# A second layer of sixteen batches laid out as one flow of rounds over five stages, with the causal zeros of the probabilities written by GpSimd

## The chip, the core and the metric

The kernel runs on one core of a Trainium2 chip. The metric is device time in microseconds (us), from start to end of one execution. The engines are TensorE (PE, with its weight loads as PEld), VectorE (DVE), ScalarE (ACT), GpSimd (POOL) and SyncE (SP), which here only issues DMAs. Each engine works through its own instructions in program order and waits on semaphores for the others.

## What is computed

Two layers follow each other over x of 16 batches x 512 rows x 128.

1. The first layer is an attention with a running memory over segments of 32 rows, 16 heads of 64. The change leaves its computation alone.
2. The second layer does, for each batch, a gated feed-forward, an attention, and a second feed-forward:

```python
# feed-forward m of batch b, expert e = b % 8 (m is 0 before the attention, 1 after it)
xl = layernorm(X) ; a = z + xl' @ attn_w + attn_b          # z: X normalised once, xl twice
h  = gelu(a @ w1[e] + b1[e]) ; y = h @ w2[e] + b2[e]
X  = X + gelu(y @ next_w + next_b)
# attention, 16 heads of 8, 512 rows
q, k, v = split(normalised(X) @ w_qkv) ; q, k = rope(q), rope(k)
S  = where(row >= column, q @ k.T / sqrt(8), -inf)
X  = X + (softmax(S) @ v) @ w_proj + b_proj
```

q and k are each split into three bf16 parts so that one bf16 product over 48 rows gives an almost exact score; three more rows carry the row maximum, also in bf16 parts. So the scores are made twice: once with rows as output partitions to find each row's maximum, and once transposed, with the negative maximum added by the product itself, ready for the exponential.

## The kernel before

**First layer** (`attn_a_layer`, lines 28 to 661): 64 tiles of 128 rows, written as rounds in which each engine works on tiles of up to five different ages, in a hardware loop. PE reads the memory with `read_memory` (L533) in pieces of 64 rows x 32 columns of its array, and updates it (L587) in pieces of 32 x 64.

**Second layer** (`mlp_attn_mlp_layers`, lines 680 to 1491): `batches` (L852) does the first feed-forward of batch 0 and part of batch 1's, then `iteration` for batches 0 to 15, fourteen of them in a hardware loop, then the second feed-forward of batch 15. All batches of X (L691) stay in SBUF. All constants and the first weights are loaded by the SP block at L878 to L913, which starts when the first layer has ended.

Inside one `iteration` the attention of batch i passes through its steps in order: rope, split into bf16 parts (`part_1` to `part_3`), transposes (L1353) with copies to QT (odd heads by DVE L1073, even heads by ACT L1244) and KT (DVE L1069), 27 `maximum` items (PE L1385, masks L1388, DVE L1081), `shift` (L1098, L1248, a DMA each), 48 `scores` items (PE L1429, masks L1432, exponential by ACT L1254), value products `pv` (L1408), `gather`, output projection, `add` (L1115). The two feed-forwards of the neighbour batches are put between these steps: the second one of batch i-1 and the first one of batch i+1. The last 10 maximum items are put between the first 10 scores items.

Q is kept as 16 heads on 128 partitions: a head's 64 rows in one half, zeros in the other, and the K of two heads fills both halves. So each score product uses all 128 rows of the array for one head. For each diagonal 128x128 block a further product of the identity with a mask of -1e30 is added into the same PSUM bank (L1388 in the maximum pass, L1432 in the scores pass; four blocks a head in each).

ScalarE keeps one set of function tables at a time. `gelu_table` (L1209) brings in the one for Gelu at the start of an iteration, and the first exponential brings in the other.

GpSimd has little in this layer: the layer-norm scales (L1156 to L1161, L1171, L1173), the adds into X (L1165) and the bias (L1176).

Of the kernel before, what the change touches and what calls it, by code (L numbers as in the profile page):

```python
# [12 lines left out]
P = 128  # L13
# [14 lines left out]
def attn_a_layer(nc, x, w_qkv, w_out, ln_g, ln_b, mem_beta, rope_cos, rope_sin, seg_mask, ident, x1):  # L28
# [9 lines left out]
    with ctx:  # L38
# [140 lines left out]
        def _(sp):  # L179
# [500 lines left out]
def mlp_attn_mlp_layers(nc, x1, w_qkv, w_proj, b_proj, ln_g, ln_b, attn_w, attn_b, w1, b1, w2, b2,  # L680
# [3 lines left out]
    with ctx:  # L684
# [6 lines left out]
        X = sb("b_x", [P, B, NC, D])  # L691

# [13 lines left out]
        idb = sb("b_idb", [P, P], BF16)  # L706
        maskf = sb("b_maskf", [P, 2, P])
        maskb = sb("b_maskb", [P, 2, P], BF16)
        warm = sb("b_warm", [P, 1])
        half = sb("b_half", [P, NC])  # L710

        w1s = sb("b_w1", [P, 2, DFF])
        w2s = sb("b_w2", [P, 2, NF, D])
        fst = sb("b_fst", [P, NC, 6])
# [18 lines left out]
        r1 = sb("b_r1", [P, NC, 2, HB, DB])  # L733
        r2 = sb("b_r2", [P, NC, 2, HB, DB])
        st = sb("b_st", [P, NC, 2, HB, HROW], BF16)
        QT = sb("b_QT", [P, HB, N], BF16)
        KT = sb("b_KT", [P, HB // 2, N], BF16)
        va = sb("b_va", [P, NC, HB, VC])
# [4 lines left out]
        PT = sb("b_PT", [P, 2, HG, 1280])  # L743
        oTs = sb("b_oTs", [P, NHG, N])
        rec = sb("b_rec", [P, NC, HB])
# [4 lines left out]
        s_const, s_x, s_set, s_fill, s_cT, s_cols = (sem(n) for n in ("const", "x", "set", "fill", "cT", "cols"))  # L750

        s_w = [sem("w0"), sem("w1")]
        s_fst, s_fmv, s_frs, s_z, s_xl = (sem(n) for n in ("fst", "fmv", "frs", "z", "xl"))
        s_xlT, s_xlTc, s_xa, s_xac = (sem(n) for n in ("xlT", "xlTc", "xa", "xac"))
        s_h, s_hc = sem("h"), sem("hc")
        s_yT, s_yTc, s_fo, s_pre, s_foc, s_fx = (sem(n) for n in ("yT", "yTc", "fo", "pre", "foc", "fx"))

        s_ast, s_amv, s_ars, s_xn, s_xnT, s_xnTc = (sem(n) for n in ("ast", "amv", "ars", "xn", "xnT", "xnTc"))
        s_qkv, s_va, s_rp, s_rs, s_p1, s_r1, s_p2, s_r2, s_p3, s_p3a = (sem(n) for n in ("qkv", "va", "rp", "rs", "p1", "r1", "p2", "r2", "p3", "p3a"))
        s_kT, s_kTc, s_qT, s_qTe, s_qTo = (sem(n) for n in ("kT", "kTc", "qT", "qTe", "qTo"))  # L760
        s_S, s_Sc = sem("S"), sem("Sc")
        s_nm, s_m3, s_mT, s_mTc, s_mq = (sem(n) for n in ("nm", "m3", "mT", "mTc", "mq"))
# [23 lines left out]
        def iteration(mlp, attn, i, first, second, nxt):  # L786
# [14 lines left out]
            if second is not None:  # L801
                attn("add", i - 1)
# [747 lines left out]
```

## Time and profile before

| | us |
|---|---|
| median of 3 runs | 2779.32 (2775.32 to 2784.14) |
| the profiled execution | 2777.32 |
| its span, first to last instruction | 2775.5 |

| share of the span | PE | PEld | DVE | ACT | POOL |
|---|---|---|---|---|---|
| busy | 90% | 59% | 69% | 58% | 38% |

The mean granted TensorE clock is 0.977 of 2.4 GHz. The page cuts the span into 40 equal slices; GpSimd's digit is 5 or 6 up to the slice where the first layer ends and 1 after it. DMA moves 17 GB/s on average. A record of a matmul is its start and a modelled end, so that matmul records overlap, and a busy PE counts tails of the pipeline in which nothing new starts. The distance between starts tells what a matmul really takes of the engine.

### The profile page before, as it was taken

The page shows a single profiled execution, that of the slowest core. Times are in us where ns is not written, and L with a number is a line of the kernel's source. Part 1 is how long each engine was busy: PE and PEld are TensorE (multiplying, and loading weights), DVE is VectorE, ACT ScalarE, POOL GpSimd, SP SyncE. Part 2 cuts the span into 40 slices and gives each one's busy share as a digit, 9 for nine tenths or more (in the row PEclk, how much of TensorE's full clock was granted, in tenths as well). Part 3 has the DMA queues.
Part 4 walks back from the last instruction along what each step waited for, and adds up shares of the span by engine and source line. Part 5 has one row for each costly group of instructions (what it writes and reads, how often), then busy time and mean ns, then how long its engine had stood idle before and what let it go on. Part 6 is the DMA issues. An engine that isn't in the chain of part 4 may idle for free. (4 is left out here: it accounts for less than half of the span.)

```text
span 2775.5 us, 101964 instructions
## 1 busy us (share of the span) xinstructions
PE 2502.9 (90%) x44225; PEld 1640.7 (59%) x44225; DVE 1908.7 (69%) x3466; ACT 1600.1 (58%) x2243; POOL 1058.0 (38%) x728
## 2 busy tenths in 40 slices
PE   6999999999999899999984899999999999999977
PEld 4767777667677667677762455555555555455543
DVE  5777777777777767777753667676666666776752
ACT  5656666566666556666632556555566555655544
POOL 5665666556566556565631011111111111111100
PEclk9999999999999999999986999999999999999998
DMA  1000000000000000000003000000000000000000
GB/s 46 13 12 12 14 12 12 13 12 13 13 13 12 13 12 12 12 13 14 9 6 96 9 21 20 20 15 20 12 20 20 20 12 20 20 20 16 20 5 9
DMA packets 66957, 47.09 MB, mean 17 GB/s; under 512 B 7675, under 2 KB 60454, under 8 KB 66598
## 3 DMA queue, kind: packets, MB, share of 16 engines
q1 hardware_dynamic: 66598, 41.69, 5.3%
q8 instruction: 300, 4.92, 0.7%
q14 instruction: 59, 0.48, 0.1%
HBM read 32.50 MB, written 8.39 MB: 15 GB/s over the span
## 5 line engine op out<-in xcount | busy, mean ns | idle before, releaser
L1081 DVE TENSOR_REDUCE b_nm<-b_ps 128x2 f32<-128x1024 f32 (+6 forms) x432 | 394.3, 943 | 50.3 <-PE b_ps L1388 45.3
L1254 ACT ACTIVATE b_PT<-b_ps 128x512 f32<-128x512 f32 (+1 forms) x768 | 351.4, 530 | 68.6 <-PE b_ps L1432 67.3
L509 PE MATMUL a_ps<-a_wqkv,a_xnT 128*128 128x512 f32 x768 | 380.7, 619 | 2.3 <-issue 1.7
L382 POOL TENSOR_TENSOR a_rc<-a_rc,a_rn 128x1024 f32<-128x1024 f32 x128 | 304.2, 2377 | 31.7 <-DVE a_rn L286 31.7
L339 DVE TENSOR_TENSOR a_mem<-a_ps,a_mem 128x1040 f32<-128x1040 f32 x128 | 158.9, 1241 | 184.8 <-PE a_ps L587 184.8
L1385 PE MATMUL b_ps<-b_KT,b_QT 128*128 128x512 bf16 (+3 forms) x1024 | 229.5, 304 | 36.4 <-DVE b_nm L1081 19.3
L1429 PE MATMUL b_ps<-b_QT,b_KT 128*128 128x512 bf16 (+3 forms) x1024 | 242.1, 306 | 20.3 <-DVE b_nm L1081 13.3
L533 PE MATMUL a_ps<-a_mem,a_sT 64*32 64x65 f32 x16384 | 213.7, 226 | 27.5 <-issue 23.4
L1165 POOL TENSOR_TENSOR b_x<-b_x,b_fo 128x512 f32 (+1 forms) x32 | 40.5, 1265 | 486.6 <-ACT b_fo L1205 486.6
L533 PEld LDWEIGHTS a_ps<-a_mem,a_sT 64*32 64x32 f32 x16384 | 178.8, 105 | 60.4 <-issue 44.8
L509 PEld LDWEIGHTS a_ps<-a_wqkv,a_xnT 128*128 128x128 f32 x768 | 132.4, 192 | 110.9 <-issue 98.9
L453 ACT ACTIVATE a_kT<-a_ps 64x1024 f32<-64x1024 f32 x128 | 130.3, 1018 | 107.9 <-PE a_ps L497 107.1
L310 DVE STREAM_TRANSPOSE a_pT<-a_pn 32x512 f32<-32x512 f32 x256 | 179.3, 700 | 3.5 <-POOL a_pn L395 0.9
L1429 PEld LDWEIGHTS b_ps<-b_QT,b_KT 128*128 128x128 bf16 x1024 | 87.7, 99 | 149.5 <-ACT b_PT L1254 108.4
L1432 PE MATMUL b_ps<-b_maskb,b_idb 128*128 128x128 bf16 x1024 | 175.6, 221 | 0.0
L1385 PEld LDWEIGHTS b_ps<-b_KT,b_QT 128*128 128x128 bf16 x1024 | 86.7, 98 | 150.4 <-DVE b_nm L1081 77.4
L1388 PE MATMUL b_ps<-b_maskb,b_idb 128*128 128x128 bf16 x1024 | 173.8, 221 | 0.0
L1408 PE MATMUL b_ps<-b_PT,b_va 128*32 128x512 f32 (+3 forms) x2048 | 171.0, 440 | 3.0 <-ACT b_PT L1254 3.0
L281 DVE TENSOR_TENSOR a_rc<-a_ps,a_cos 128x1024 f32<-128x1024 f32 x128 | 156.1, 1219 | 16.0 <-ACT a_sq L435 14.9
L286 DVE TENSOR_TENSOR a_rn<-a_ps,a_sin 128x512 f32<-128x512 f32 x256 | 165.0, 687 | 0.0
L1156 POOL TENSOR_SCALAR b_ft<-b_fmv 128x4 f32<-128x4 f32 x32 | 21.7, 678 | 372.9 <-DVE b_fmv L985 372.9
L403 POOL TENSOR_TENSOR a_u<-a_v,a_prevv 128x1024 f32<-128x1024 f32 x64 | 151.2, 2362 | 24.9 <-PE a_ps L587 24.8
(161 smaller groups left out, 5311.0 us busy)
## 6 DMA issues: line engine op xcount, KB each, us to landing
b_w<-in_L_ffn_w_dram SPq DMA_DIRECT2D x64, 256.0 KB, 3.0
a_xin<-in_L_attn_a_x_dram SPq DMA_DIRECT2D x64, 64.0 KB
a_xres<-in_L_attn_a_x_dram SPq DMA_DIRECT2D x64, 64.0 KB
x_dram<-a_xout SPq DMA_DIRECT2D x64, 64.0 KB
out_dram<-b_x SPq DMA_DIRECT2D x16, 256.0 KB, 2.3
a_wqkv<-in_L_attn_a_w_qkv_dram SPq DMA_DIRECT2D x4, 256.0 KB, 5.6
b_QT<-b_mT SPq DMA_DIRECT2D x64, 12.0 KB
a_wqkv<-in_L_attn_a_w_qkv_dram SPq DMA_DIRECT2D x1, 512.0 KB, 4.6
```

Of the source, the lines that this page charges most:

```text
L286: last = nc.vector.tensor_tensor(every(rn[:, i, :], e), every(src, 1 - e), sn, ALU.mult)
L310: last = nc.vector.transpose(pT[rows, :, rows], pn[rows, :].rearrange("p (h m) -> p h m", m=SEG))
L382: nc.gpsimd.tensor_tensor(r, r, rn[:, i, :], ALU.add).then_inc((s_qr, s_kr)[i], 1)
L509: last = nc.tensor.matmul(ps[:, b0 + j, :], xnT[:], wq[:, c:c + 512], start=True, stop=True)
L533: last = nc.tensor.matmul(ps[toks, b0 + 2 * a + q, j * MC:(j + 1) * MC], sT[dims, i, hp, toks], mem[dims, g, q, b, j, :], start=True, stop ...
L1081: nc.vector.tensor_reduce(nm[:, 0, c, h:h + nh].rearrange("p (b h) -> p b h", b=banks), S, AX.X, ALU.max, negate=True).then_inc(s_Sc, 1)
L1254: nc.scalar.activation(PT[:, h // HG % 2, h % HG, PT_AT[k]:PT_AT[k] + w], ps[:, head_bank(n_), 0:w], ACT.Exp, scale=float(DB) ** -0.5).the ...
L1385: nc.tensor.matmul(ps[:, b0 + b, at:at + w], QT[:, h, cols_of(c)], KT[:, h // 2, 0:w], start=(at == 0), stop=False, skip_group_check=True)
L1388: last = nc.tensor.matmul(ps[:, b0 + b, at + c * P:at + w], idb[:], maskb[:, 0, :], start=False, stop=True, skip_group_check=True)
L1408: last = nc.tensor.matmul(ps[VC * k:VC * (k + 1), 6 + G % 2, j * P:N], va[:, j, G * HG + k, :], PT[:, G % 2, k, KEY_AT[j]:KEY_AT[j] + N - ...
L1429: nc.tensor.matmul(ps[:, head_bank(n_), at:at + w], KT[:, h // 2, cols_of(j)], QT[:, h, j * P:N], start=(m == 0), stop=False, skip_group_c ...
L1432: last = nc.tensor.matmul(ps[:, head_bank(n_), at:at + P], idb[:], maskb[:, 1, :], start=False, stop=True, skip_group_check=True)
```

## The change

Everything that changes is in the second layer, apart from one call. The parts are:

1. **Rounds.** `flow` runs rounds i from -3 to 17, all written out without a hardware loop. A round works on five batches at once, at fixed places of a list for each engine: feed-forward 0 of batch i+2 (`stage(2, ...)`), split and maximum pass of batch i+1, scores of batch i, the last scores and the outputs of batch i-1 with its second feed-forward, and the end of the second feed-forward of batch i-2.
2. **PSUM by a planner's lists.** `RING_ORDER` gives out three pairs of banks in turn to 55 uses a round (22 maximum items, 24 scores items, 4 transposes, 2 projections, 2 shifts and the normalised rows), and PE waits before each use for the reader of the use three before it. Banks 0 and 1 go to the feed-forward and to outputs by `MAIN_ORDER` and `SIDE_ORDER`.
3. **Half rows of the array.** Q is kept like K, two heads on 128 partitions without zeros. A scores item and a maximum item now hold two heads: one product on array rows 0 to 63, one on rows 64 to 127, into two banks. There are 24 exponentials of 2x512 or 2x256 for 48, and 22 maxima for 27.
4. **Masks.** The scores pass has none. In the maximum pass each block's mask is two products of 64 rows, over 128 and over 64 columns, for each head. After the three exponentials of a head pair, GpSimd zeroes the forbidden ones by two `affine_select` (768 and 256 elements a partition), and the value products wait for that.
5. **Copies.** The transposed Q and K are copied whole: two copies by DVE and two by ACT for each batch.
6. **Table loads.** The Gelus of a round stand in five places between exponentials; `gelu_table` is gone.
7. **Memory and loads.** X has 8 slots and each batch is loaded on its own. The constants (now in 26 DMAs) and the weights of the first two feed-forwards are issued inside the first layer, ahead of its last four stores.
8. Smaller: rope in two halves, output copies and `gather` by groups of four heads, v in three slots.

```diff
+        def flow(iteration):
+            for i in range(-AHEAD, B + BEHIND):
+                def stage(ahead, do, *args):
+                    if 0 <= i + ahead < B:
+                        do(i + ahead, *args)
+                iteration(stage, i)
...
+            begin_next(sp)
             for g in range(NG):
                 store((NSEG - 1) * NG + g, g, NSEG - 1)
...
+                for hp, a, at, bank in each:
+                    rows = head_rows(a)
+                    nc.tensor.matmul(ps[:, bank, at:at + w], QT[rows, b % 2, hp, cols_of(c)], KT[rows, b % 2, hp, 0:w],
+                                     start=(at == 0), stop=False, skip_group_check=True)
+                for r in range(2):
+                    for hp, a, at, bank in each:
+                        rows = head_rows(a)
+                        last = nc.tensor.matmul(ps[:, bank, at + c * P + HROW * r:at + w], idh[rows, r, :], maskb[rows, r, HROW * r:],
+                                                start=False, stop=(r == 1), skip_group_check=True)
...
+            def scores(b, n_):
...
+                for m, (j, at, w) in enumerate(T_ITEMS[k]):
+                    for a in range(2):
+                        rows = head_rows(a)
+                        last = nc.tensor.matmul(ps[:, b0 + a, at:at + w], KT[rows, b % 2, hp, cols_of(j)], QT[rows, b % 2, hp, j * P:N],
+                                                start=(m == 0), stop=True, skip_group_check=True)
...
+            def causal_zeros(b, hp):
+                h = 2 * hp % HG
+                firsts = PT[:, hp // 2 % 2, h:h + 2, :].rearrange("p h (k c) -> p h k c", c=BANK)[:, :, :, 0:P]
+                last = PT[:, hp // 2 % 2, h:h + 2, KEY_AT[3]:KEY_AT[3] + P]
+                pool.wait_ge(s_Tc, b * NT_B + (hp + 1) * NTI)
+                pool.nop(nofuse=True)
+                nc.gpsimd.affine_select(firsts, firsts, pattern=[[0, 2], [0, 3], [1, P]], compare_op=ALU.is_ge, fill=0.0,
+                                        base=0, channel_multiplier=-1)
+                nc.gpsimd.affine_select(last, last, pattern=[[0, 2], [1, P]], compare_op=ALU.is_ge, fill=0.0,
+                                        base=0, channel_multiplier=-1).then_inc(s_sel, 1)
...
             def outputs(b, G, j):
                 if j == 0:
+                    wait_bank("pv", b, G)
+                    pe.wait_ge(s_sel, b * HB // 2 + 2 * (G + 1))
...
+                stage(0, probabilities, 6)
+                stage(2, mlp_gelu, 0, 0)
+                stage(2, mlp_gelu, 0, 1)
+                stage(2, mlp_gelu, 0, 2)
+                stage(0, shift, 1)
+                stage(2, mlp_gelu, 0, 3)
+                stage(0, probabilities, 7)
+                stage(-2, mlp_gelu_out, 1)
+                stage(0, probabilities, 8)
```

## Rows read from the trace of the kernel before

**Rows 1.** Busy time by stretch: start:end, length, busy of PE, PEld, DVE, ACT, POOL, PEclk, DMA.
```profile
700.00:1000.00 300.00, 279.77 (x7235) 205.67 (x7237) 216.60 (x358) 181.09 (x199) 180.67 (x107) 0.99 0.04 12
2054.80:2131.70 76.90, 70.56 (x569) 39.65 (x568) 53.54 (x109) 45.44 (x82) 11.60 (x13) 1.00 0.06 18
1460.00:1520.00 60.00, 22.65 (x58) 11.01 (x58) 20.55 (x58) 9.46 (x14) 8.68 (x12) 0.63 0.39 111
2746.00:2776.00 30.00, 14.77 (x34) 6.26 (x34) 4.61 (x18) 6.71 (x9) 3.70 (x5) 0.67 0.03 9
```

**Rows 2.** Lines L1115 and L1209: min/median/max ns, first and last start.
```profile
L1115 DVE TENSOR_TENSOR b_x<-b_ps,b_x x16: 680/682/690, 1594.8 to 2745.8; 128x512 f32 x13, 128x512 f32<-128x512 f32 x3
L1209 ACT ACT_TABLE_LOAD  x15: 1283/1283/1283, 1592.1 to 2668.4; - x15
```

**Rows 3.** Longest waits of PE's weight loads in 2054.8 to 2131.7: total us, times, longest.
```profile
PEld b_ps L1429 <- ACT b_PT L1254: 6.9, 16, 0.8
PEld b_ps L1385 <- DVE b_nm L1081: 4.5, 11, 0.8
```

**Rows 4.** Timeline of PE, one head of scores: start us, us, engine, line, form.
```profile
2107.47 0.39 PE L1429 MATMUL b_ps<-b_QT,b_KT 128*128 128x512 bf16 x1
2107.69 0.22 PE L1432 MATMUL b_ps<-b_maskb,b_idb 128*128 128x128 bf16 x1
...
2108.24 0.38 PE L1429 MATMUL b_ps<-b_QT,b_KT 128*128 128x512 bf16 x1
```

**Rows 5.** Timeline of PE's weight loads in the first layer, tiles of the array.
```profile
1311.39 0.70 PEld L533 LDWEIGHTS a_ps<-a_mem,a_sT 64*32 64x32 f32 x64
...
1316.25 0.78 PEld L587 LDWEIGHTS a_ps<-a_u,a_sk 32*64 32x64 f32 x64 [0.76 <-issue]
```

**Rows 6.** Groups of 2054.8 to 2131.7 by form: count, busy us, mean ns, idle before.
```profile
L1254 ACT ACTIVATE b_PT<-b_ps 128x512 f32<-128x512 f32 x32 | 17.8, 599 | 3.7 <-PE b_ps L1432 3.6
L1081 DVE TENSOR_REDUCE b_nm<-b_ps 128x2 f32<-128x1024 f32 x8 | 9.4, 1219 | 0.6 <-PE b_ps L1388 0.6
L1254 ACT ACTIVATE b_PT<-b_ps 128x256 f32<-128x256 f32 x16 | 6.3, 392 | 0.0
L1081 DVE TENSOR_REDUCE b_nm<-b_ps 128x2 f32<-128x768 f32 x6 | 5.5, 950 | 0.7 <-PE b_ps L1388 0.7
L1073 DVE COPY b_QT<-b_ps 64x2048 bf16<-64x2048 bf16 x2 | 2.4, 1224 | 0.0
```

**Rows 7.** Timeline of ACT in the first layer: start us, us.
```profile
1316.71 1.02 ACT L434 ACTIVATE a_ex<-a_ps 128x1024 f32<-128x1024 f32 x1
```

**Rows 8.** A GpSimd group of the page: count, busy us, mean ns, idle before.
```profile
L382 POOL TENSOR_TENSOR a_rc<-a_rc,a_rn 128x1024 f32<-128x1024 f32 x128 | 304.2, 2377 | 31.7 <-DVE a_rn L286 31.7
```

**Rows 9.** Two GpSimd lines in 1595 to 2590: count, min/median/max ns.
```profile
L1165 POOL TENSOR_TENSOR b_x<-b_x,b_fo x26: 1262/1265/1270, 1610.2 to 2553.1; 128x512 f32 x26
L1156 POOL TENSOR_SCALAR b_ft<-b_fmv x26: 225/708/1192, 1597.4 to 2575.0; 128x4 f32<-128x4 f32 x26
```

**Rows 10.** Timeline between the layers: start us, us, idle before and its releaser.
```profile
1459.60 0.29 DVE L345 TENSOR_TENSOR a_xout<-a_ps,a_xres 128x128 f32<-128x128 f32 x1 [0.74 <-PE a_ps L634]
1462.85 0.42 SPq L880 DMA_DIRECT2D b_x<-x_dram  x1
1471.41 0.86 DVE L980 BATCH_NORM_STATS2 b_fst<-b_x 128x6 f32<-128x128 f32 x4
1488.15 3.78 PE L1321 MATMUL b_ps<-b_xaT,b_w 128*128 128x512 f32 x4 [6.21 <-DMA b_w<-in_L_ffn_w_dram]
1518.92 1.22 DVE L1035 TENSOR_TENSOR b_qc<-b_ps,b_cos 128x1024 f32<-128x1024 f32 x1 [5.32 <-ACT b_va L1220]
```

**Rows 11.** Timeline of the end of the kernel.
```profile
2739.75 1.97 PE L1450 MATMUL b_ps<-b_idf,b_oTs 128*128 128x128 f32 x16 [0.80 <-DVE b_oTs L1102]
2764.18 3.70 PE L1325 MATMUL b_ps<-b_hT,b_w 128*128 128x512 f32 x8
2772.82 0.39 SPq L910 DMA_DIRECT2D out_dram<-b_x  x1
```

More of the change, by code:

```diff
@@ L852, in batches @@
[L852 to L876 removed]
+        AHEAD, BEHIND = 3, 2
@@ new lines, in uses @@
+        def uses(order):
+            return [(kind, i + ahead, k) for i in range(-AHEAD, B + BEHIND) for kind, ahead, k in order if 0 <= i + ahead < B]
+        ring, main, side = uses(RING_ORDER), uses(MAIN_ORDER), uses(SIDE_ORDER)
+        pair_of = {use: 2 + 2 * (n % 3) for n, use in enumerate(ring)}
+        user_before = {use: use_ for users, turns in ((ring, 3), (main, 1), (side, 1)) for use_, use in zip(users, users[turns:])}
+        RUNS = [(m, b) for kind, b, m in main if kind == "rows"]
@@ new lines, in mlp_attn_mlp_layers, with read_out @@
+        run_of = {run: n for n, run in enumerate(RUNS)}
+        def read_out(kind, b, k):
+            if kind == "scores":
+                return s_Tc, b * NT_B + k + 1
+            if kind == "max":
+                return s_Sc[k // NMAX], b * NMAX + k % NMAX + 1
+            if kind == "shift":
+                return s_mTc, b * 2 + k + 1
+            if kind == "norm":
+                return s_xnTc, b + 1
+            if kind == "qkv":
+                return s_rp, b * 2 + k + 1
+            if kind == "split":
+                return s_stc[k], b + 1
+            if kind == "rows":
+                return s_xlTc, run_of[k, b] + 1
+            if kind == "attn":
+                return s_xac, run_of[k, b] + 1
+            if kind == "up":
+                return s_hc, run_of[k // NF, b] * NF + k % NF + 1
+            if kind == "down":
+                return s_yTc, run_of[k, b] + 1
+            if kind == "next":
+                return s_pre, run_of[k, b] + 1
+            if kind == "pv":
+                return s_pvc, b * NHG + k + 1
+            if kind == "gather":
+                return s_gm, b * NHG + k + 1
+            if kind == "output rows":
+                return s_o2Tc, b + 1
+            assert kind == "out"
+            return s_x3, b + 1
@@ L936, in chunks, with iteration @@
+            def iteration(stage, i):
+                stage(5, load_later)
+                stage(-1, reload, 1)
+                stage(0, shift, 1)
+                stage(-2, store)
+                stage(3, reload, 0)
+                stage(1, shift, 0)
+            load(0)
+            load(1)
+            for b in range(2, 4):
+                load(b)
+            flow(iteration)
+            for k in range(2):
+                sp.wait_ge(s_out[k], 16 * (B // 2))
+        CONSTS = 26 * 16
         def chunks(ap):
@@ new lines, in mlp_next, with norm_rows @@
+            def mlp_next(b, m):
+                wait_bank("next", b, m)
+                pe.wait_ge(s_yTc, run_of[m, b] + 1)
+                for c in range(NC):
+                    last = nc.tensor.matmul(ps[:, 0, cols_of(c)], yT[:, cols_of(c)], wn[:], start=True, stop=True)
+                last.then_inc(s_fo, 1)
+            def norm_rows(b):
+                b0 = pair_of["norm", b, 0]
+                wait_bank("norm", b, 0)
+                pe.wait_ge(s_xn, b + 1)
+                for c in range(NC):
+                    last = nc.tensor.transpose(ps[:, b0, cols_of(c)], xn[:, c, :], idf[:])
+                last.then_inc(s_xnT, 1)
```

1146 lines of the change are left out of this document (596 added, 550 removed).

## The prediction

> **What bounds the kernel now.** First the busy time by stretch [rows 1]. In one period of the second layer PE is busy 70.6 of 76.9 us, DVE 53.5, ACT 45.4 and GpSimd 11.6; the clock is full. The period itself comes from the starts of the add that ends each attention: (2745.8 - 1594.8) / 15 = 76.7 us [rows 2]. The time is 1463 us of first layer [rows 10], 57 us from there to batch 0's rope, sixteen batches, and some 30 us of tail. PE bounds a batch, but not alone: the waits of its weight loads show it held by ACT's exponentials (6.9 us a batch) and by DVE's maxima (4.5 us) [rows 3], since the steps of one attention follow each other, and so ACT leads one half of a batch and DVE the other. The reader should see two things there. A busy PE counts tails: from start to start, a score product of 512 columns takes 0.22 us, its mask of 128 columns 0.055, and a whole head 0.77 us [rows 4], although each record is longer; an f32 pass of 512 columns takes about 0.43 (8 passes in 3.70 less one tail of 0.2) [rows 11]. Counted so, by columns, a batch takes of PE: scores and maxima 32 x 0.77 = 24.6, two feed-forwards 19.4, value products 8.5, transposes of the split 3.5, the projection 2.6, the rest 3.8, together about 62 us. The other 15 us of the period are waits and tails. Rounds can take back those, and half rows of the array take from the 62.
>
> **PE after.** A scores item is two heads. In the first layer, products on tiles of 64 rows x 32 columns start 0.70 / 64 = 0.011 us apart [rows 5]; one of 65 columns in f32 lasts 65/512 x 0.43 = 0.055 us alone, so five run at once, while only four column places exist: products on different rows do run together. With that, a pair of heads takes the 0.55 us of one head without masks, plus 0.05 for the second weight load: 8 x 0.6 = 4.8 us for the scores of a batch, for 12.3 before. The maximum pass takes the same 4.8 plus masks. Each of 32 blocks has four products, (128 and 64 columns) x 2. If they overlap by rows, they take 192 columns, 0.08 us; if each costs what a mask costs now, 0.22 us. That is 2.6 to 7.0 us; I take the middle, 4.8, as no row shows 64-row weights of 128 columns in turn. So attention products cost 14.4 us for 24.6: PE falls by 10.2 (8.0 to 12.4) to about 51.5 us. Constants in place of register arithmetic in the waits also take out a few tenths.
>
> **ACT after.** The 48 exponentials are 24.1 us now [rows 6]. A 1024-wide activation takes 1.02 [rows 7] and a 512-wide one 0.60, so 16 x 1.02 + 8 x 0.60 = 21.1, 3.0 less. The two half copies of Q become two whole copies; a copy's time goes by its columns, 2048 as before. But the order has five places where Gelus stand between exponentials (three Gelus and one, an output Gelu, another, two, two), each with a table load on either side: 10 loads a round for 2, at 1.283 us [rows 2] +10.3 us. ACT: 45.4 - 3.0 + 10.3 = 52.7 us. This is where the change costs what it does not show.
>
> **DVE after.** Two half copies of Q go away (-2.4) [rows 6]. The maxima cover the same columns; 14 items of 1024 at 1.22 and 8 of 768 at 0.95 are 24.7 us against some 25.4 by the same durations now [rows 6], -0.7. Rope in halves and the gather in quarters add fixed costs, about +0.8. DVE: 53.5 - 2.3 = 51.2 us.
>
> **GpSimd after.** It gets eight pairs of selects of 768 + 256 elements. No row shows a select. An add of two operands takes 2.377 us for 1024 elements [rows 8], and I take that as the price: 2.4 x 8 = 19, so GpSimd stands at 31 us a round. From below, DVE's 1.2 us for 1024 elements [rows 6] gives 10 us; above, twice the add gives 38 us, 50 us in all. Anywhere in this range it is hidden behind the other engines as long as it stays under the round. Its queue matters more: behind a select wait the layer-norm scales and the adds into X, and a select itself waits behind an add that waits for ACT's output Gelu. The value products of a group follow their last exponential by two or more scores items in PE's list, so a select of 2 us is mostly covered, and a late one costs PE directly.
>
> **The two on one port.** The scale L1156 takes 0.225 us at best and 1.192 at worst, 13 of 26 times, while DVE runs a product of two SBUF operands of 1.19 us; the add L1165, in other neighbourhoods, never varies [rows 9]. So some pairs of instructions exclude each other. Turned round, a DVE instruction of that kind (rope sum, three subtractions, six small copies, about 5.5 us a round in ten instructions) may wait for a running select, at worst 1.8 us. With GpSimd selecting a third of the time I count 1 us a round, 0 to 5. The Trainium skill (SBUF — State Buffer, Summary: rules for kernel authors) says that the second of the two blocks fully while DVE has two SBUF inputs or works in its two-port mode, which speaks against giving GpSimd more work here; by that rule the copies and the row scalings would stand in line too, and the trace agrees for L1156 alone.
>
> **The round.** Three engines stand at 51 to 53 us where one stood at 62. None of them can fill a round alone: each needs the others' results through three pairs of banks. Each pair is used 18 times a round and a use lasts about 0.4 + 1.2 + 0.3 us, 35 us together, so the ring itself has slack. From below, a round can hardly be shorter than 55 (ACT's 52.7 at 96%). From above, PE's busy time of 70.6 less 10.2 is 60.4, and the first layer, which is such a flow of rounds, keeps PE busy 279.8 of 300 us, 93% [rows 1]: 65 us. Some of the tails in the 60.4 vanish when the next product waits ready. I take 61 us.
>
> **The ends.** The first layer ends at 1459.6 and the second starts at 1462.85 in both. Before, the first statistics wait until 1471.4 for the constants, and the first up product waits for weights, idle 6.2 us [rows 10]. Both are loaded earlier now, the 30 more DMAs standing ahead of stores whose data come later: -11 us, so round -2 takes 46 for 57. Round -1 has batch 0's split and most maxima: DVE about 38 us busy, 45 long. Round 0 lacks the second feed-forward and round 14 the first: 52 each. Then the flow drains: round 15 with 21 scores items and a feed-forward, 31; round 16 from the last value products to the last Gelus, 31; round 17, from the down products to the store, 10. In the trace of before 33 us pass from the last gather to the store [rows 11], which rounds 16 and 17 repeat. Together 267 us, and 13 full rounds between: 13 x 61 = 793.
>
> **Sum.** 1463 + 267 + 793 = 2523, and 1.8 us that the profiled execution (2777.3) has beyond its span: 2525 us. The profiled execution is 2.0 below the median of the runs, well inside what is rounded here. Less than 0.3% (8 us) is about what a measurement of this kernel can't tell from no change.
>
> **Rivals.**
> *A, packed rounds.* ACT's floor binds and everything else fits: 55 us a round, the masks at their low price. 2525 - 13 x 6 = 2447. For it: no engine is over 53. Against it: in-order queues and three nearly equal loads. 0.12.
> *B, three engines in each other's way.* The table loads stand in front of exponentials that PE waits for, and the port adds up to 5 us: 67 to 70 us a round, 2603 to 2642. For it: PE waits for ACT's exponentials already [rows 3], and 10 loads are 12.8 us in which no bank is freed. 0.16.
> *C, the half rows don't run together.* Then a pair costs two heads, 1.07 us, and the masks 7.0 us a batch: 17.1 + 7.0 = 24.1, PE stays at 61.5 us; at the share of 90% that rounds allow it needs 68: 2523 + 13 x 7 + 2 = 2616. Against it stand the 0.011 us of [rows 5], though with short products only. 0.07.
> *D, slower than before, by GpSimd.* If a pair of selects costs more than (round - 11.6) / 8, GpSimd sets the round. Since 14 rounds' worth must hold 1312 us less the ends, the kernel gets slower from a round of (2775.5 - 1463 - 267) / 13 = 80.4 us, that is from 8.6 us a pair, 3.6 times the add of the same size. At 10 us: 91.6 us a round and 2523 + 13 x 30.6 = 2921. Nothing in the trace excludes an instruction that no row shows. 0.04.
> The forecast, rounds of 57 to 66 us, has 0.61.
>
> **How the numbers follow.** The forecast's own range is 2473 to 2590. The range of 8 in 10 takes in most of A, B and C: 2440 to 2640. All cases but D are faster by well over 0.3%: faster 0.95, within 0.3% 0.01, slower 0.04.
>
> **What would show it.** Right: adds (the s_x3 step) about 61 us apart in the middle; PE busy some 57 us a round; ten table loads of 1.28 us a round; the pairs of score products starting within 0.06 us of each other; selects of 1 to 2.5 us a pair; DVE 51 us a round. Wrong if the second product of a pair starts when the first ends (C); if GpSimd is busy over 80% (D); if DVE's instructions of two operands are much longer than their 1.2 and 0.7 us (B); if the granted clock falls below 0.9 in the middle, as it does between the layers, where it is 0.63 with PE busy a third of the time [rows 1]. The error that I fear most is the share that in-order queues leave idle: 3 us a round are 39 us of the result.

## The result and the profile after

The changed kernel takes 2557.1 us, median of 4 runs (2553.0 to 2559.7), against 2777.3 (2769.5 to 2784.1) for the kernel before beside it. The ratio is 0.921 with an interval of 0.918 to 0.924, some 220 us less. 2525 was forecast, with a range of 2440 to 2640. The profiled execution is 2559.7 us, its span 2558.0.

First the busy times by stretch of the changed kernel, one stretch of the first layer, one period in the middle, the 60 us between the layers and the end. The columns are those of [rows 1].

```profile
700.00:1000.00 300.00, 282.90 (x7313) 207.66 (x7311) 217.84 (x361) 180.06 (x198) 180.25 (x106) 0.99 0.05 13
...
1955.00:2015.00 60.00, 58.92 (x565) 29.22 (x564) 52.32 (x110) 52.43 (x64) 21.80 (x29) 1.00 0.10 29
...
1480.00:1540.00 60.00, 22.55 (x52) 10.67 (x53) 25.87 (x64) 12.18 (x19) 8.54 (x12) 0.61 0.06 16
2495.00:2558.00 63.00, 41.90 (x224) 18.93 (x224) 10.67 (x30) 27.56 (x34) 10.54 (x16) 0.83 0.03 11
```

The second row answers to the second of [rows 1]: 60.0 us for 76.9, PE busy in 98% of it, ACT up by 7 us, GpSimd up by 10. The next view gives the adds that end each attention, which were 76.7 us apart [rows 2].

```profile
L1115 DVE TENSOR_TENSOR b_x<-b_ps,b_x x16: 680/682/693, 1654.5 to 2527.4; 128x512 f32<-128x512 f32 x16
```

Taken one by one, twelve gaps are 59.8 to 60.2 us, and the last three 58.9, 51.9 and 42.0. So the plan's uniform rounds are 60.0 us long. Next, the groups by form in that period, which answer to [rows 6]. A select on GpSimd is here priced for the first time.

```profile
L1316 ACT ACTIVATE b_PT<-b_ps 128x1024 f32<-128x1024 f32 x16 | 16.1, 1023 | 1.4 <-PE b_ps L1504 1.3
L1316 ACT ACT_TABLE_LOAD x5 | 6.4, 1283 | 0.1
...
L1316 ACT ACTIVATE b_PT<-b_ps 128x512 f32<-128x512 f32 x8 | 4.8, 594 | 0.2 <-PE b_ps L1504 0.2
L1251 ACT ACT_TABLE_LOAD x3 | 3.8, 1283 | 1.3 <-PE b_ps L1421 1.3
...
L1264 ACT ACT_TABLE_LOAD x2 | 2.6, 1283 | 0.9 <-DVE b_pre L1012 0.9
...
L1200 POOL TENSOR_SCALAR_AFFINE_SELECT b_PT<-b_PT 128x768 f32<-128x768 f32 x8 | 9.0, 1119 | 20.9 <-ACT b_PT L1316 20.9
...
L1202 POOL TENSOR_SCALAR_AFFINE_SELECT b_PT<-b_PT 128x256 f32<-128x256 f32 x8 | 3.3, 411 | 0.0
```

Ten table loads, 12.8 us; a pair of selects 1.12 + 0.41 = 1.53 us. The timeline of PE shows two maximum items (start, length, tile of the array), where [rows 4] showed one head of scores.

```profile
1957.68 0.39 PE L1478 MATMUL b_ps<-b_KT,b_QT 64*128 64x512 bf16 x2
1957.90 0.25 PE L1483 MATMUL b_ps<-b_maskb,b_idh 64*128 64x128 bf16 x4
1957.99 0.38 PE L1478 MATMUL b_ps<-b_KT,b_QT 64*128 64x512 bf16 x2
1958.21 0.25 PE L1483 MATMUL b_ps<-b_maskb,b_idh 64*128 64x128 bf16 x4
1958.38 0.70 PE L1421 MATMUL b_ps<-b_xaT,b_w 128*128 128x512 f32 x1
```

Two products of 512 columns, one for each head, take 0.22 us from start to start, what one took before, and the four mask products of a block 0.09 more. The half rows do run side by side.

**Columns against busy time.** Counted as the forecast counts (0.22 us for 512 bf16 columns, 0.43 for an f32 pass of as many), a round holds of PE: scores and maxima 2 x 4.3, masks 2.6, the 36 f32 passes of 512 columns of the feed-forwards 15.4, value products 8.5, split 3.4, projection 2.6, all transposes and narrow products in f32 6.8, shift 0.4: 48.3 us (estimate). PE's busy time is 58.9. The other 11 us are what the experiments had to explain.

**Between the layers.** Timelines of DVE and of PE, the end of the first layer to the first transpose of the second.

```profile
1472.17 0.29 DVE L354 TENSOR_TENSOR a_xout<-a_ps,a_xres 128x128 f32<-128x128 f32 x1 [0.74 <-PE a_ps L643]
...
1478.39 0.87 DVE L972 BATCH_NORM_STATS2 b_fst<-b_x 128x6 f32<-128x128 f32 x4 [2.36 <-DMA b_x<-x_dram]
...
1486.73 5.18 DVE L962 MEMSET b_va<- 128x6144 f32 x1 [1.23 <-issue]
1492.71 3.47 DVE L962 MEMSET b_st<- 128x4096 uint32 x1 [0.80 <-issue]
```
```profile
1497.17 1.09 PE L1401 MATMUL b_ps<-b_idf,b_xl 128*128 128x128 f32 x4 [21.38 <-DVE b_st L967]
```

The normalised rows are written by 1484.8, but PE's list begins with a wait for all of DVE's fills of v and of the split tile, which no product of round -2 needs: 12 us. And the first layer ends 12.6 us later than in [rows 10].

The next views are of DVE and of the stretches from there to the first add. The rope of batch 0, where the plan's round -2 ends, starts 55.4 us after the end of the first layer. From it to the first add are 127.0 us, in which the granted clock is 0.74 in the first half and 0.93 in the second.

```profile
1527.55 0.69 DVE L1040 TENSOR_TENSOR b_qc<-b_ps,b_cos 128x512 f32<-128x512 f32 x1 [3.60 <-ACT b_va L1276]
```
```profile
1527.50:1591.00 63.50, 40.58 (x334) 23.48 (x333) 50.15 (x97) 24.56 (x36) 7.29 (x10) 0.74 0.02 5
1591.00:1654.50 63.50, 55.33 (x567) 29.16 (x564) 50.58 (x101) 42.11 (x52) 18.87 (x26) 0.93 0.08 23
```

### The profile page after: what moved, and what is told of

Same layout as the page of the kernel before. It is cut to its first block and busy times, and to the rows that moved or that the text cites. A ratio compares the mean times of both kernels' runs of the same rounds, so it can differ in the third digit from the quotient of the medians.

```text
span 2558.0 us, 99413 instructions
## 1 busy us (share of the span) xinstructions
PE 2339.4 (91%) x44225; PEld 1488.6 (58%) x44225; DVE 1899.9 (74%) x3499; ACT 1702.1 (67%) x1973; POOL 1216.7 (48%) x984
## 5 line engine op out<-in xcount | busy, mean ns | idle before, releaser
L1080 DVE TENSOR_REDUCE b_nm<-b_ps 128x2 f32<-128x1024 f32 (+2 forms) x352 | 385.5, 1120 | 73.7 <-PE b_ps L1483 72.8
L1316 ACT ACTIVATE b_PT<-b_ps 128x1024 f32<-128x1024 f32 (+1 forms) x384 | 325.0, 881 | 40.1 <-PE b_ps L1504 38.7
L1200 POOL TENSOR_SCALAR_AFFINE_SELECT b_PT<-b_PT 128x768 f32<-128x768 f32 x128 | 137.9, 1077 | 382.2 <-ACT b_PT L1316 382.2
L436 ACT ACTIVATE a_xnT<-a_ps,a_bcol,a_gcol 128x128 f32<-128x128 f32 x64 | 29.3, 458 | 215.6 <-PE a_ps L513 215.6
L478 ACT ACTIVATE a_oT<-a_ps 128x1024 f32<-128x1024 f32 x64 | 66.1, 1033 | 152.8 <-PE a_ps L577 152.8
L384 POOL TENSOR_SCALAR a_vs<-a_mv 128x1 f32<-128x1 f32 x64 | 12.2, 190 | 317.7 <-DVE a_mv L278 317.5
L398 POOL TENSOR_TENSOR a_sq<-a_ex,a_sq 128x1024 f32<-128x1024 f32 x64 | 152.6, 2384 | 13.4 <-ACT a_ex L448 13.4
L404 POOL TENSOR_TENSOR a_pn<-a_pe,a_prs 128x512 f32<-128x512 f32 x64 | 67.4, 1052 | 184.6 <-DVE a_prs L313 184.6
L596 PEld LDWEIGHTS a_ps<-a_u,a_sk 32*64 32x64 f32 x8192 | 102.7, 131 | 89.5 <-issue 89.2
L398 POOL TENSOR_TENSOR a_sk<-a_ex,a_sk 128x1024 f32<-128x1024 f32 x64 | 150.7, 2354 | 0.0
```

What stands on the lines that cost most here:

```text
L398: nc.gpsimd.tensor_tensor(to, ex[:, i, :], to, ALU.add).then_inc((s_sq, s_sk)[i], 1)
L1080: nc.vector.tensor_reduce(nm[:, 0, c, h:h + 2 * np_].rearrange("p (h b) -> p b h", b=2), S, AX.X, ALU.max, negate=True).then_inc(s_Sc[half ...
L1316: nc.scalar.activation(PT[:, G % 2, h:h + 2, PT_AT[k]:PT_AT[k] + w], ps[:, b0:b0 + 2, 0:w], ACT.Exp, scale=float(DB) ** -0.5).then_inc(s_T ...
```

## The experiments

The kernel before, run beside them each time, had a median of 2786.5 us with experiments 1 to 4, 2778.5 with 5 to 8 and 2780.9 with 9 to 12, so times of different groups are compared to some 5 us only. The distances between adds carry the verdicts: the first fourteen of the fifteen are alike to 0.3 us in the two profiles of the changed kernel, the last is 42.0 in one and 44.2 in the other.

**1. The fill waits moved.** Theory: the wait for fills costs what it shows, 12 us once.

```diff
-                if i == -2:
+                if i == -1:
                     pe.wait_ge(s_set, 5)
                     pe.wait_ge(s_fill, 3 + NC)
```

ACT's wait for the same fills moves likewise, to before its first copy of v.

> Only the places of two waits move: TensorE and ScalarE wait for VectorE's memsets before round -1 and before the first copy of v, instead of ahead of all of round -2. In the changed kernel xl of batch 0 was ready at 1484.7 us and the first transpose started at 1497.1, right after the last memset. Theory that these 12 to 13 us are on the path: 2557 - 12.5 = 2544.5 (2542 to 2547). Rival, that the bias add behind the memsets in VectorE's order, or the granted clock, takes the gap back: 2554 or more.

2547.5 us (2543.3 to 2552.5), ratio 0.914 (0.912 to 0.917). The timeline of PE at the same place:

```profile
1484.66 1.09 PE L1401 MATMUL b_ps<-b_idf,b_xl 128*128 128x128 f32 x4 [8.17 <-DVE b_xl L990]
1486.67 1.12 PE L1408 MATMUL b_ps<-b_idf,b_z 128*128 128x128 f32 x4 [0.93 <-ACT b_xlT L1241]
```

The first add comes 170.1 us after the end of the first layer instead of 182.3, and the adds stay 60.0 us apart. Batch 0's rope starts 42.0 us after the end of the first layer for 55.4, and from there the way to the first add is the old one, 128.1 us. The 12 us are shown, and this kernel beats both. Its time is 0.5 us above the range expected.

**2. No table loads.** Gelu replaced by functions of the exponential's table set (the Gelu itself is left out), 12.8 us less of ACT a round.

```diff
-                nc.scalar.activation(hT[:, j, :], ps[:, j % 2, :], ACT.Gelu, ...)
+                nc.scalar.activation(hT[:, j, :], ps[:, j % 2, :], ACT.Identity, ...)
-                nc.scalar.activation(fo[:], pre[:], ACT.Gelu)
+                nc.scalar.activation(fo[:], pre[:], ACT.Copy)
```

> Leaves out Gelu: Identity and Copy stand in its place, at the same length of instruction, so that no table is loaded in the second layer; the output is another. ScalarE loses 10 loads x 1.283 = 12.8 us a round of its 52.4. Theory A, the round of 60.0 us is TensorE's own queue (48 us of columns and some 12 us of starts behind waits), ScalarE only touches it: rounds 58 to 60, time 2527 to 2557. Theory B, the table loads hold the banks and with them TensorE: rounds 55 or less, 2480 or less.

2543.9 us (2538.8 to 2548.3), adds 59.0 us apart. ACT falls by 13 us and the round by 1.0:

```profile
1955.00:2015.00 60.00, 59.43 (x572) 29.70 (x567) 53.34 (x110) 39.51 (x54) 22.27 (x31) 1.00 0.10 29
```

**3. No selects.** The probabilities keep their forbidden values (the causal zeros are left out), and the value products wait for the exponentials.

```diff
-                    pe.wait_ge(s_sel, b * HB // 2 + 2 * (G + 1))
+                    pe.wait_ge(s_Tc, b * NT_B + 2 * NTI * (G + 1))
```

> Leaves out the causal zeros of the probabilities: no select on GpSimd, the value products wait for the exponentials alone, so the output is another. Theory A (selects hidden): rounds 59.5 to 60, time 2549 to 2557. Rival (the wait of the value products and the shared port cost time): rounds 58 or less, 2530 or less; VectorE's longest small copy, 0.96 us in the changed kernel, falls back to 0.29 in either case.

2546.7 us (2543.6 to 2548.0), adds mostly 59.7 to 59.8 us apart, so the selects cost 0.2 to 0.3 us a round. The time is 2 us below the range of the theory that the rounds bear out. The selects also cost some 6 us once, ahead of the first add: from batch 0's rope to it are 121.3 us here and 122.5 in experiment 5, which has no selects either, against 127.0 to 128.4 in four profiles with the selects and all of the maxima (the changed kernel twice, experiments 1 and 8). DVE goes from 52.3 to 51.4 us. One line of DVE tells where that lies, in the changed kernel and in this one:

```profile
L1058 DVE COPY b_st<-b_st x16: 288/959/961, 1535.1 to 2422.5; 128x512 bf16<-128x512 bf16 x16
```
```profile
L1058 DVE COPY b_st<-b_st x16: 286/290/290, 1529.5 to 2409.2; 128x512 bf16<-128x512 bf16 x16
```

A copy of 0.29 us takes 0.96 beside a select. In the other direction the select of 768 elements has a minimum of 0.865 and a mean of 1.08 us. Both are paid in time that other engines cover. The copy has one SBUF input. By the rule that the forecast named (the Trainium skill, SBUF — State Buffer, Summary: rules for kernel authors) a copy in DVE's two-port mode would stand in line too, which the trace of before did not show; this pair of rows agrees with it.

**4. Both heads in the same array rows.** Each second product of a pair reads rows 0 to 63 as the first one does, so that nothing can run side by side (the second head's scores are replaced by the first's).

```diff
-                    rows = head_rows(a)
+                    rows = head_rows(0)
```

> Both heads of a pair are taken from array rows 0 to 63, in scores, maxima and masks; same forms and numbers of instructions, but the second head's scores are the first's. If half rows run together in the changed kernel, as the 0.22 us of two products of 512 columns say, then a pair costs 1.07 us for 0.53 in each pass, 8.5 us a round more, and the masks of a block 0.16 us for 0.09, 2.2 us more: a round of 70 to 73 us, time 2557 + 15 x (10 to 13) = 2707 to 2752. If they did not, nothing changes: 2557.

2695.4 us (2685.7 to 2704.3), ratio 0.967. Adds 69.2 to 69.3 us apart, a little less than the 70 to 73 expected, and PE busy all the time:

```profile
1955.00:2015.00 60.00, 60.00 (x516) 33.07 (x516) 49.54 (x106) 44.53 (x56) 18.84 (x29) 1.00 0.10 28
```
```profile
1956.77 0.60 PE L1504 MATMUL b_ps<-b_QT,b_KT 64*128 64x512 bf16 x2
1957.22 0.48 PE L1478 MATMUL b_ps<-b_KT,b_QT 64*128 64x384 bf16 x2
```

The pair of 512 columns now takes 0.45 us for 0.22. Side by side the half rows are worth 9.3 us a round, 138 us of the kernel.

**5 and 6. Masks put back into the scores pass, and masks taken out of the maximum pass.** In 5 the scores get 64 and 128 columns of masks as in the maximum pass, and there are no selects. In 6 the maxima run over forbidden scores too.

```diff
+                for r in range(2):
+                    for m, (j, at, w) in enumerate(T_ITEMS[k]):
+                        for a in range(2):
+                            last = nc.tensor.matmul(ps[:, b0 + a, at:at + HROW * (r + 1)], idh[rows, r, :],
+                                                    maskTb[rows, r, 0:HROW * (r + 1)], start=False, stop=(r == 1), ...)
```
```diff
-                for r in range(2):
-                    for hp, a, at, bank in each:
-                        last = nc.tensor.matmul(ps[:, bank, at + c * P + HROW * r:at + w], idh[rows, r, :], ...)
```

> The changed kernel with the causal masks put back into the products of the scores, as 64-row products of 64 and 128 columns for both heads of a pair side by side, and the selects on GpSimd taken out. If TensorE sets the round: its busy columns in the scores pass grow by about the 2.9 us that the same masks take in the maximum pass (33 us pairs of them in parallel), the adds stand about 63 us apart instead of 60.0, and the time is about 2600 us (2585 to 2615). If the round is set by something else (rival), the adds stay 60 us apart and the time is within 6 us of the changed kernel's 2557. Either way GpSimd's busy time falls from 21.8 us to about 10 us a round, which the run without the selects showed to be worth 0.2 us.

> The changed kernel with the mask products of the maximum pass left out (the maximum is then taken over forbidden scores too; the exponentials are still zeroed by the selects, so it leaves out the mask of the maximum alone). If TensorE sets the round: minus 2.9 us a round, adds 57 us apart, 2557 - 16 x 2.9 = 2511 us (2503 to 2522). If ScalarE and VectorE with their waits set it instead (ScalarE 52.4, VectorE 52.3 of 60): adds 59.5 to 60 us apart, 2548 to 2557 us.

5: 2570.5 us (2569.4 to 2573.8), adds 61.7 to 61.8 us apart. 6: 2545.7 us (2537.2 to 2550.4), adds 59.1 to 59.4 us apart. The middle of each, 5 first:

```profile
1955.00:2015.00 60.00, 59.33 (x676) 31.81 (x675) 50.04 (x109) 50.85 (x63) 8.24 (x13) 1.00 0.10 29
```
```profile
1955.00:2015.00 60.00, 57.86 (x454) 26.43 (x451) 53.79 (x111) 53.35 (x66) 22.85 (x31) 1.00 0.11 32
```

The same 2.6 us of columns cost 1.8 us when added and give back 0.8 when taken. Neither theory stood as written: PE is the nearest limit in one direction, and a little under it stands another. For the choice that the change made, selects in place of masks, the price is clear: 1.8 us a round, 18 to 19 us against experiments 7 and 8, whose rounds are those of the changed kernel. The rounds alone would make it more; the selects give some 6 us of it back ahead of the first add (experiment 3).

**7. Half of the last block's maxima.** DVE reads half the columns of the last query block (half of its keys are left out of the maximum).

```diff
+                if c == 3:
+                    S = S[:, :, :, 0:w // 2]
```

> The changed kernel with the maxima over the last query block (1024 x 2 columns' worth of reads) taken over half of their columns, so VectorE's work falls by about 4.2 us a round (leaves out half the keys of that block's maximum). If TensorE sets the round and VectorE's time is hidden: adds 60 us apart, 2551 to 2559 us. If VectorE is on the path as much as ScalarE was (1.0 us for 12.8 us taken from ScalarE): up to 0.5 us a round, 2549 us. If VectorE is the co-bound: 56 to 58 us a round, 2495 to 2525 us.

2551.3 us (2545.1 to 2554.9), adds 60.0 us apart, with DVE at 48.4 instead of 52.3. DVE is not on the path of a full round. It is on the path before the first add: from batch 0's rope to that add are 120.0 us for 127.0.

**8. More waits that are long satisfied.**

```diff
                 for k in range(HG):
+                    if k:
+                        pe.wait_ge(s_fill, 3)
                     last = nc.tensor.matmul(...)
```

> The changed kernel with one more wait, on a semaphore long since reached, ahead of each product but the first in the output products of the second layer: some 48 more waits a round on TensorE's queue, no work added. TensorE's busy time is 58.9 of 60 us by the page but its columns at 2.4 GHz are only about 48 us, so about 11.7 us a round lie in starts behind waits, about 0.1 us for each of some 110 groups. By that theory each added wait costs 0.05 to 0.1 us: 2.4 to 5 us a round, 2595 to 2637 us. Rival: a wait already reached costs nothing, and the 11.7 us are real waits for banks: 2557 us.

2552.4 us (2545.2 to 2555.7), adds 60.0 us apart, PE busy 58.9. My theory of the 11 us, that each wait costs the start behind it even when it is long reached, falls.

**9. One part alone, in the kernel before.** The selects go in and the scores masks out (and the buffer of the probabilities gets whole banks, so that a select can step through them), and the order of work stays the old one, one head a product.

```diff
-                    last = nc.tensor.matmul(ps[:, head_bank(n_), at:at + P], idb[:], maskb[:, 1, :], ...)
...
-                    pe.wait_ge(s_Tc, i * (HB * NTI) + (G + 1) * HG * NTI)
+                    pe.wait_ge(s_sel, i * (HB // 2) + (G + 1) * HG // 2)
...
-                if part == "norm":
+                if part == "scores" and m % (2 * NTI) == 2 * NTI - 1:
+                    causal_zeros(i, m // (2 * NTI))
+                elif part == "norm":
```

> One part alone: the kernel before, in its own order of work, with the 64 mask products of the scores pass left out and the selects on GpSimd put in (the maximum pass keeps its masks). By columns TensorE loses 64 x 0.055 = 3.5 us of the 76.7 a batch. If that time is on the path and the selects are covered as they are in the changed kernel: 16 x 3.5 = 56 us less, 2722 us (2710 to 2740). Rival: in the old order the value products of a group stand close behind its last exponentials, so the select (about 1.5 us a pair, 8 pairs a batch) becomes a new wait that gives it back: 2770 to 2830 us. Its trace also shows where a first layer ends in a kernel with the old second layer: at 1460 as before if the 3 to 15 us later end in the runs so far belongs to the change, anywhere in 1459 to 1475 if it is run to run.

2854.8 us (2845.9 to 2860.3), ratio 1.027 (1.023 to 1.030): 74 us slower than the kernel before, though PE has less to do, and beyond the 2830 that the worse of the two theories allowed. Adds are 82.0 us apart for 76.7. The longest waits of PE in twelve batches, then the timeline of GpSimd where they arise and of PE at the same time:

```profile
PE b_ps L1421 <- POOL b_PT L1175: 65.4, 24, 3.8
PE b_ps L1366 <- ACT b_st L1251: 18.4, 12, 1.5
```
```profile
2072.13 1.28 POOL L1189 TENSOR_TENSOR b_x<-b_x,b_bproj 128x512 f32 x1 [1.30 <-DVE b_xn L1024]
2073.36 0.87 POOL L1173 TENSOR_SCALAR_AFFINE_SELECT b_PT<-b_PT 128x768 f32<-128x768 f32 x1
2074.18 0.41 POOL L1175 TENSOR_SCALAR_AFFINE_SELECT b_PT<-b_PT 128x256 f32<-128x256 f32 x1
2074.56 0.23 POOL L1156 TENSOR_SCALAR b_ft<-b_fmv 128x4 f32<-128x4 f32 x1
2074.87 0.19 POOL L1157 TENSOR_SCALAR b_ft<-b_fmv 128x4 f32<-128x4 f32 x1
2075.23 2.02 POOL L1161 TENSOR_TENSOR b_ft<-b_ft,b_half 128x4 f32<-128x4 f32 x2 [0.16 <-POOL b_ft L1157]
2077.21 0.87 POOL L1173 TENSOR_SCALAR_AFFINE_SELECT b_PT<-b_PT 128x768 f32<-128x768 f32 x1
2078.03 0.41 POOL L1175 TENSOR_SCALAR_AFFINE_SELECT b_PT<-b_PT 128x256 f32<-128x256 f32 x1
```
```profile
2072.89 1.85 PE L1442 MATMUL b_ps<-b_QT,b_KT 128*128 128x512 bf16 x8
2078.50 1.45 PE L1421 MATMUL b_ps<-b_PT,b_va 128*32 128x512 f32 x8 [3.76 <-POOL b_PT L1175]
```

A pair of selects costs 1.28 us here and GpSimd is busy 20.5 of 80 us. Yet the selects stand in its queue behind the bias add and the layer-norm scales, the value products wait for the second of them for 3.8 us, and the waits sum to 65.4 / 12 = 5.4 us a batch, for 0.2 at the same place in the kernel before.

The batches are longer by 5.3 us, but that is the same number partly by chance. Without the masks PE is busy 3 us a batch less (67.7 for 70.6), so its idle time grows by 8.2 us. Of these 5.2 are the waits for selects and 1.0 a wait for DVE before the shift; the rest was not taken apart. The granted clock plays a part too: it is 0.98 or less in every batch here, while the kernel before has eight batches of 76.4 to 76.7 us at 1.00 and five of 77.7 to 77.9 us at 0.98.

**10. Wider selects.** Four selects for two, over all 2560 elements of a pair of heads.

```diff
-                nc.gpsimd.affine_select(firsts, firsts, pattern=[[0, 2], [0, 3], [1, P]], ...)
+                nc.gpsimd.affine_select(firsts, firsts, pattern=[[0, 2], [0, 3], [1, 2 * P]], ...)
+                nc.gpsimd.affine_select(more, more, pattern=[[0, 2], [1, P]], ..., base=2 * P, ...)
+                nc.gpsimd.affine_select(most, most, pattern=[[0, 2], [1, 2 * P]], ..., base=2 * P, ...)
```

> The changed kernel with the selects spread over all 2560 elements of a pair of heads, in four instructions for two (the added elements are allowed ones and keep their values, nothing is left out). The two selects of a pair take 1.53 us for 1024 elements, so the four take about 3.9 us: GpSimd goes from 21.8 to about 41 us of the 60. If the selects stay covered as long as GpSimd stays under the round: 60 to 60.5 us a round, 2557 to 2565 us. If the shared port costs DVE in proportion to GpSimd's time: the 0.2 us a round that the selects cost grows to 0.5, 2562 us. If the later release of the value products (3.9 us behind the last exponential instead of 1.5) comes onto the path: 62 to 66 us a round, 2583 to 2635 us.

2615.8 us (2611.5 to 2623.2). Adds 62.6 to 64.3 us apart, with a mean over twelve of 63.5. The groups by form, 1955 to 2018:

```profile
L1202 POOL TENSOR_SCALAR_AFFINE_SELECT b_PT<-b_PT 128x1536 f32<-128x1536 f32 x8 | 14.1, 1766 | 15.2 <-ACT b_PT L1322 15.2
L1206 POOL TENSOR_SCALAR_AFFINE_SELECT b_PT<-b_PT 128x512 f32<-128x512 f32 x8 | 5.0, 627 | 0.0
L1208 POOL TENSOR_SCALAR_AFFINE_SELECT b_PT<-b_PT 128x256 f32<-128x256 f32 x8 | 4.3, 536 | 0.0
...
L1204 POOL TENSOR_SCALAR_AFFINE_SELECT b_PT<-b_PT 128x256 f32<-128x256 f32 x8 | 3.3, 413 | 0.0
```

That is 26.7 / 8 = 3.34 us a pair, and GpSimd is busy 34.8 us in 63.5, far from full. PE's waits before the value products in 1700 to 2500, which in the changed kernel are 2.3 us in twelve rounds:

```profile
PE b_ps L1519 <- DVE b_o L1109: 24.3, 13, 1.9
PE b_ps L1519 <- POOL b_PT L1208: 10.7, 13, 0.8
```

Over thirteen rounds these are 2.7 us a round, 2.5 more than before the widening. The first line names DVE as the reader of the bank. The same products wait for the selects too, and the trace puts a double wait down to one of the two; the excess came with the wider selects. The rounds themselves come in two lengths, 62.6 to 62.8 us and 64.2 to 64.3, and the granted clock parts them:

```profile
1779.00:1841.70 62.70, 58.62 (x564) 29.34 (x564) 54.60 (x110) 52.49 (x65) 35.59 (x45) 1.00 0.09 27
1841.70:1906.00 64.30, 60.09 (x564) 29.41 (x564) 54.82 (x111) 52.62 (x65) 35.20 (x45) 0.97 0.09 27
```

So of the 3.5 us by which the mean round grew, 2.7 are there at full clock, and 0.8 come with the lower clock of the longer rounds. Wider selects also hold DVE up more: it is busy 54.7 us a round for 52.4, and PE waits 12.8 / 13 = 1.0 us a round for its copies of K, which it hardly does in the changed kernel. How the 2.7 us divide between the wait for the selects and the slower DVE stays open. That 1.8 us more a pair puts the selects on the path, by one way or the other, is shown.

**11. Down products in pairs.** Theory: a lone f32 product of 512 columns takes 1.06 us to the next start (1961.50 to 1962.56) and one of a chain of two 0.96 (1966.35 to 1968.27), so part of the 11 us is in changes between kinds of products. The kernel of experiment 1, with three moves in PE's list, of which this is the first:

```diff
-                stage(-2, mlp_down, 1, 2)
                 stage(0, scores, 1)
                 stage(-1, gather, 2)
+                stage(-2, mlp_down, 1, 2)
```

> A version for speed: the run with the fill waits moved to round -1, and in TensorE's list each down product of the feed-forward moved down to stand next to the following one of its pair (three moves; products and waits are the same). In the changed kernel a single f32 product of 512 columns between products of other shapes takes 1.05 us from start to start, 0.53 a pass, and in a chain about 0.46 a pass. If that exposed start is on the path: 4 pairs save 0.1 to 0.2 us each, the adds stand 59.3 to 59.7 us apart, and the time is 5 to 8 us under the run with the fill waits moved (2547.5): 2540 to 2543. If the round is held by the turns of the banks between the engines instead, 60.0 us apart and 2545 to 2550, or more where a later down product makes ScalarE wait: up to 2560.

2555.4 us (2548.3 to 2563.7), adds 61.0 to 61.1 us apart: slower by 1.1 us a round. The time lies in the last range expected (up to 2560), the distance of the adds in none. PE's busy time in the middle falls to 57.5 of 60 us, and twelve rounds show a wait that was not there:

```profile
PE b_ps L1504 <- ACT b_PT L1316: 15.0, 24, 1.0
```

That is 15.0 / 12 = 1.25 us a round. With the down products gone from between them, the scores items come before ACT has freed their banks. So some of the 11 us is time in which PE would have waited anyway.

**12. The changed kernel again.**

> The changed kernel itself, beside the others of this call, to see how far a time of one call stands from another's: 2551 to 2560 us, adds 60.0 us apart. The first layer, which the change leaves alone, ended at 1472.2 in its profile and between 1463 and 1475 in eight kernels with the same first layer, against 1459.6 in the kernel before: if that is run to run, this one ends anywhere in that range.

2552.9 us (2540.5 to 2557.0), ratio 0.919 (0.917 to 0.922), adds 60.0 us apart, span 2538.8. Its first layer ends 20 us earlier than in the first profile of the same kernel:

```profile
1451.67 0.29 DVE L354 TENSOR_TENSOR a_xout<-a_ps,a_xres 128x128 f32<-128x128 f32 x1 [0.74 <-PE a_ps L643]
```

From there to the first add are 181.1 us for 182.3. The eleven other profiles with this first layer end it between 1463.3 and 1475.1, experiment 9 with the old second layer at 1466.2. A spread from run to run as wide as this takes in the later end.

## Why the prediction held, and where it did not

- **PE's columns.** 51.5 us forecast, 48.3 by the count above. The pair at one head's time is right (0.22 us for two products). The masks were taken in the middle of 2.6 to 7.0; they take the low end, 0.09 us a block. The value products' 8.5 and the split's 3.5 were right.
- **ACT** 52.7 forecast, 52.4 measured; ten loads of 1.283 us, as said. What they cost the time (experiment 2) is 1.0 us a round of their 12.8.
- **DVE** 51.2 forecast without the port, 52.3 measured, and 51.4 with the selects gone: the port's 1 us is there, but it does not lengthen a full round by as much (0.2 to 0.3 us with all of the selects).
- **GpSimd** 31 forecast, 21.8 measured. The select was priced at the two-operand add's 2.4 us for a pair and takes 1.53. The lower bound, DVE's duration, was nearer.
- **The round** 61 us forecast, 60.0 measured, but not by the right sum, so that the nearness is in part luck. It was taken between PE's busy time less 10.2 and a flow with PE at 93%. PE is busy 98% of it, with 11 us of that beyond the columns. The experiments exclude a price of satisfied waits (8) and DVE (7), and bound ACT at 1.0 us and masks at 0.8. How the rest divides between exposed starts of f32 products and waits too short to show apart stays open.
- **The ends: the step that failed.** From the end of the first layer to the first add the plan gives 46 + 45 + 52 + 17 = 160 us (the add stands 17 us into its round: PE's round begins at 1997.1, the add is at 2014.6); it took 182.3. Three steps of the ends failed.
  - Round -2, which the plan ends at batch 0's rope, took 55.4 us for 46. "Round -2 takes 46 for 57" looked at loads alone, and not at what else stands first in PE's list: the wait for the fills. Without that wait it takes 42.0 (experiment 1), so the 11 us put down for the loads are not what failed.
  - Rounds -1 and 0 and the 17 us behind them took 127.0 us for 114. The plan gave them no lower clock and no price for a chain of single steps; the granted clock was 0.74 and 0.93 in their two halves. Leaving out the selects takes some 6 us off this stretch (3 and 5), halving the last maxima 7 (7). So it is held by steps that a full round hides; how the 13 us divide stays open.
  - The drain: from the add at 2433.5 to the last instruction, the plan gives 35 + 31 + 31 + 10 = 107 us; it took 124.5. A drained round of one batch's steps in a chain was too short at 31: the two last gaps between adds are 51.9 and 42.0 us.
- **The sum of the misses.** First layer +9 (1472.2 for 1463), head +22, middle 779 for 793, -14, tail +18: 35 us, which with 2523 is the span of 2558.0. The two ends missed by 40 us together, and the middle took 14 of it back.
- **Rival A** (55 us): none of it. Even with 12.8 us of ACT or 3.9 of DVE gone the round stays at 59 or above.
- **Rival B** (67 to 70 us): the pieces are there, ten loads and the port, but measured one at a time they are worth 1.0 and 0.2 to 0.3 us a round.
- **Rival C** did not happen, but its price was right: 68 us a round forecast, 69.2 where it was made to happen (4). Its time was put too low, 2616 for 2695, mostly because it shares the forecast's misses in the first layer and at the ends, 49 us; rounds 1.2 us longer than the 68 and longer ends account for the rest.
- **Rival D** did not happen in the new order, and its point was put much too far out. It let GpSimd decide where its whole time fills the round, at 8.6 us a pair for a loss. In fact the wait for the select decides, by place: 1.28 us a pair make the old order 74 us slower (9), and 3.3 us a pair cost the new one 3.5 us a round (10), part of it perhaps by way of DVE. The forecast's remark that "a late one costs PE directly" was the right mechanism, without a price.

So where did the 220 us come from? The half rows are worth 138 us (4) and selects for masks about 18 (5), both measured inside the new order. The remaining 60 or so were not measured by themselves. That they lie in the rounds and what goes with them is argued by elimination and not shown. What is shown is that the new order covers the selects: they cost it 0.2 to 0.3 us a round (3), where the old order became 5.3 us a batch longer although its masks were gone (9).

## What to carry to other kernels

Work handed to an idle engine is priced by its place in two queues and not by that engine's share: ask what stands ahead of it there, and how long after its input the consumer stands in its own list. In a flow of stages, read the head and the drain as chains of one item, look at each engine's first wait, and take the clock there from a trace and not from the middle. When several engines are near one another, a great cut can give little and a small move can cost as much: here a quarter of ACT's work was worth 2% of the round, and three moved products cost as much.

## What the runs showed that was not expected

- Two products on array rows 0 to 63 and 64 to 127 with 512 columns start to start in 0.22 us together, and in 0.45 when both use the same rows.
- 48 further waits a round on a semaphore long reached cost PE nothing (60.0 us both ways).
- Where nothing holds it up, a select costs 0.87 us for 768 f32 elements a partition, 0.41 for 256 and 1.51 for 1536; the means over a kernel, with DVE at work, are 1.08, 0.41 and 1.70. Beside it a DVE copy of one bf16 operand takes 0.96 us for 0.29.
- The same first layer ends anywhere from 1451.7 to 1475.1 us, and the same second layer's full rounds repeat to 0.3 us.
- The same work comes in two lengths, by the granted clock: 76.4 or 77.8 us a batch in the kernel before (1.00 and 0.98), 62.7 or 64.2 us a round in experiment 10 (1.00 and 0.97). In the changed kernel PE is busy 98% of a round and the clock is 1.00 in twelve rounds of twelve.
